# Two recurrent layers with a residual sum: a new order of work on every engine, and layer 1's bias as the bias operand of tanh

### Which function is being tuned?

```python
# layer 0, for every sequence b, time s, feature h
f = sigmoid(x @ W_f.T + b_f);  i = sigmoid(x @ W_i.T + b_i)
f_n, i_n = f / (f + i + EPS), i / (f + i + EPS)
log_c = cumsum(log(f_n + EPS), axis=time)                 # so exp(log_c) is a running product
scaling = exp(log_c[last] - log_c_shifted_by_one)         # a product over the steps from s to the end
hidden = cumsum(scaling * i_n * (x @ W_h.T + b_h), axis=time) + exp(log_c) * cond
x = x + hidden
# layer 1: a plain recurrent layer over the result
xp = x @ Wx + b
for t in range(64):  h = tanh(xp[:, t] + h @ Wh);  out[:, t] = x[:, t] + h      # h starts as cond
```

### What does the change do?

1. Layer 1's bias is no longer added by matmuls. It is loaded like the other biases into a column of `bias` and is the bias operand of every tanh. The 36 `project_bias` matmuls, the 11 small DVE operations that built their bf16 parts, a memset and two of the DMAs on ACT's queue go.
2. The tables of the recurrence are new: nearly all pieces and transposes stand in odd slots, and fillers stop in a chunk once pieces have begun. Pieces run hi parts first, so the first four of a chunk wait only for `x_hi`.
3. The order on PE, ACT and DVE in stage 1 is written out anew: gates start before W_h is transposed, the inverses go in groups (0) (1,2) (3,4) (5,6) (7) instead of (0) (1) (2,3) (4,5) (6,7), the candidates are in another order and in other banks, a gate runs its hi parts before it waits for `x_lo`. The candidate of chunk 2 is moved to `x_rows`, which needs no wait for the last inverses.
4. In stages 2 and 3 splits stand at other steps of ACT's queue, and DVE's calls are in another order.

The core of the diff:

```diff
-        CAND_ORDER = [7, 6, 5, 4, 0, 3, 1, 2]
-        CAND_BANK = [CAND, CAND, CAND, CAND, XT, CAND, 0, 2]
-        INVERTED = [(0,), (1,), (2, 3), (4, 5), (6, 7)]
-        def split_after(c):
-            if c == 0:
-                return {1: (0, 1), 5: (1, 0), 6: (1, 1)}
-            if c == 1:
-                return {4: (2, 0), 5: (2, 1)}
-            if c == 2:
-                return {0: (3, 0), 1: (3, 1), 6: (4, 0), 7: (4, 1)}
-            return {5: (c + 2, 0), 6: (c + 2, 1)} if c + 2 < NCH else {}
-        OUT_STEPS = [(), (5, 6), (2, 3), (4, 5)]
-        TRANSPOSES = [[0] * 16,
-                      [0] * 9 + [2] * 4 + [0] * 3,
-                      [0] * 3 + [2] * 4 + [0] * 9,
-                      [0] * 7 + [2] * 4 + [0] * 5]
-        PIECES = [[0] * 16,
-                  [0] * 13 + [9, 6, 9],
-                  [0] * 7 + [3] * 6 + [2] * 3,
-                  [0] + [2] * 6 + [0] * 4 + [3, 2, 3, 2, 2]]
+        CAND_ORDER = [7, 6, 5, 0, 3, 4, 1, 2]
+        CAND_BANK = [6, 6, 4, 6, 4, 0, 0, 2]
+        SPLIT_AFTER = [{0: ((0, 1),), 5: ((1, 0), (1, 1))},
+                       {2: ((2, 0), (2, 1))},
+                       {0: ((3, 0), (3, 1)), 6: ((4, 0),)},
+                       {0: ((4, 1),), 6: ((5, 0),)},
...
+        OUT_STEPS = [[], [4, 5], [3, 5], [1, 3]]
+        TRANSPOSES = [[0, 0, 0, 0, 0, 0, 0, 0, 0, 0, 0, 0, 0, 0, 0, 0],
+                      [0, 0, 0, 0, 0, 0, 4, 4, 0, 0, 0, 0, 0, 0, 0, 0],
+                      [0, 0, 0, 2, 0, 6, 0, 0, 0, 0, 0, 0, 0, 0, 0, 0],
+                      [0, 4, 0, 4, 0, 0, 0, 0, 0, 0, 0, 0, 0, 0, 0, 0]]
+        PIECES = [[0, 0, 0, 0, 0, 0, 0, 0, 0, 0, 0, 0, 0, 0, 0, 0],
+                  [0, 0, 0, 0, 0, 0, 0, 0, 0, 6, 0, 10, 0, 2, 0, 6],
+                  [0, 0, 0, 0, 0, 5, 0, 5, 0, 0, 0, 5, 0, 3, 2, 4],
+                  [0, 0, 0, 0, 0, 2, 0, 4, 0, 4, 0, 4, 0, 5, 0, 5]]
...
                     nc.scalar.activation(h_t[:, c % 2, a, cols(t)],
-                                         ps[:, 4 * (c % 2) + 2 * a + t % 2, cols(t // 2)], ACT.Tanh)\
+                                         ps[:, 4 * (c % 2) + 2 * a + t % 2, cols(t // 2)], ACT.Tanh,
+                                         bias=bias[:, 3, a:a + 1])\
                         .then_inc(h_ready, 1)
...
-            for th in range(2):
-                by_suffix_first(th)
-                product_first(th)
...
+            by_suffix_first(0)
+            product_first(0)
+            chain(0, 0, 4)
+            plus_decay(0, 0)
+            by_suffix_first(1)
+            first_layer(0, 0)
+            product_first(1)
+            x1_rest(0, 0)
+            chain(0, 4, 8)
+            plus_decay(0, 1)
+            by_suffix(6)
+            first_layer(0, 1)
+            moved_product(1)
+            x1_rest(0, 1)
+            x_sum(1)
+            chain(1, 0, 4)
+            chain(1, 4, 8)
...
+            out_sum(2, 0)
+            out_sum(2, 1)
+            x_sum(5)
+            x1_rest(4, 0)
+            x1_rest(4, 1)
+            chain(5, 0, 4)
+            chain(5, 4, 8)
+            plus_decay(5, None)
+            first_layer(5, None)
+            out_sum(3, 0)
...
-            def project_bias(c, bank, n, first=True):
-
-                a = bank // 2
-                nc.tensor.matmul(ps[:, 4 * (c % 2) + bank, n], bx_part[:, a * P:(a + 1) * P], ones[:, 0:n.stop - n.start],
-                                 start=first, stop=False, skip_group_check=True)
...
                     if slot == 15:
...
-                        for bank in (0, 2):
+                        for bank in (0, 2, 1, 3):
                             project_bank(1, bank, (0, 1), slice(0, T // 2))
...
-                idle = not transposes[slot] and not pieces[slot] and slot % 2 and slot < 2 * T - 2
+                idle = not transposes[slot] and not sum(pieces[:slot + 1]) and slot % 2 and slot < 2 * T - 2
```

More of the change, by code:

```diff
@@ new lines, in build, with moved_out @@
+        CAND_BANK = [6, 6, 4, 6, 4, 0, 0, 2]
+        PRODUCTS = [7, 6, 5, 4, 3]
+        MOVED_TO = {1: "h 1", 2: "rows 0"}
+        PLACES = {"h 1": h_t[:, 1], "den 2": den[:, 2], "den 3": den[:, 3],
+                  "rows 0": x_rows[:, 0].rearrange("p (a c) -> p a c", a=HALVES),
+                  "rows 1": x_rows[:, 1].rearrange("p (a c) -> p a c", a=HALVES)}
+        MOVED = {c: PLACES[MOVED_TO[c]] for c in MOVED_TO}
+        MOVED_ORDER = [1, 2]
+        MOVED_PRODUCTS = [1, 2]
+        def moved_out(place):
+            return max((MOVED_PRODUCTS.index(c) + 1 for c in MOVED_TO if MOVED_TO[c] == place), default=0)
@@ L308, in out_rows @@
                 act.wait_ge(o_in_psum, T // 2 * c + 2 * part + 2)
+                if c < 2 and part == 0 and moved_out(f"rows {c}"):
+                    act.wait_ge(w_moved_ready, moved_out(f"rows {c}"))
                 if c >= 2 and part == 0:
@@ new lines, in _ @@
+            product(4)
+            x_sum(0)
+            ratio(7)
+            suffixes(6)
+            i_by_den(7)
+            suffixes(7)
+            by_suffix_first(0)
[11 more added lines that the diff above has]
+            moved_product(1)
@@ new lines, in _ @@
+            out_sum(0, 0)
+            out_sum(0, 1)
+            x1_rest(2, 0)
+            x_sum(3)
+            x1_rest(2, 1)
+            chain(3, 0, 4)
+            chain(3, 4, 8)
+            plus_decay(3, None)
+            first_layer(3, None)
+            out_sum(1, 0)
+            out_sum(1, 1)
+            x_sum(4)
+            x1_rest(3, 0)
+            chain(4, 0, 4)
+            x1_rest(3, 1)
+            chain(4, 4, 8)
+            plus_decay(4, None)
+            first_layer(4, None)
@@ new lines, in _ @@
+            out_sum(2, 0)
[8 more added lines that the diff above has]
+            out_sum(3, 0)
+            out_sum(3, 1)
+            chain(6, 0, 4)
+            x_sum(6)
+            x1_rest(5, 0)
+            x1_rest(5, 1)
+            chain(6, 4, 8)
+            plus_decay(6, None)
+            first_layer(6, None)
@@ L649, in _ @@
+            out_sum(4, 0)
+            out_sum(4, 1)
+            x_sum(7)
+            x1_rest(6, 0)
+            chain(7, 0, 4)
+            x1_rest(6, 1)
+            chain(7, 4, 8)
+            out_sum(5, 0)
+            plus_decay(7, None)
+            first_layer(7, None)
+            x1_rest(7, 0)
+            out_sum(5, 1)
+            x1_rest(7, 1)
+            out_sum(6, 0)
+            out_sum(6, 1)
+            out_sum(7, 0)
             for k in range(T // 2):
@@ L677, in transpose_x, with split_products @@
                 last.then_inc(xt_in_psum, 1)
-            def split_products(to, w_hi, w_lo, c, dk, a, at, start=False, stop=False):
+            def split_products(to, w_hi, w_lo, c, a, n, parts):
                 rows = slice(a * P, (a + 1) * P)
-                for n, (w, v) in enumerate(((w_lo, x_hi), (w_hi, x_lo), (w_hi, x_hi))):
-                    last = nc.tensor.matmul(to, w[:, dk, rows], at(v[:, c, dk]), start=start and n == 0,
-                                            stop=stop and n == 2, skip_group_check=True)
-                return last
@@ L687, in all_cols @@
-            def all_cols(v):
-                return v
-            def gates(n):
+                if parts != "lo":
+                    for dk in range(HALVES):
+                        last = nc.tensor.matmul(to, w_lo[:, dk, rows], x_hi[:, c, dk], start=dk == 0, stop=False,
+                                                skip_group_check=True)
+                        last = nc.tensor.matmul(to, w_hi[:, dk, rows], x_hi[:, c, dk], start=False, stop=False,
+                                                skip_group_check=True)
```

427 lines of the change are left out of this document (229 added, 198 removed).

### What does the profiler show before the change?

The page is one execution under the profiler, slowest core; times in us unless marked ns, Lnnn a source line. Parts: engine busy times, 40 slices in busy tenths (PEclk is TensorE's granted clock), DMA queues, the critical chain, the costliest instruction groups (busy, mean ns, idle before and its releaser), DMA issues.

```text
span 226.7 us, 3325 instructions
## 1 busy us (share of the span) xinstructions
PE 202.9 (89%) x1256; PEld 172.9 (76%) x1256; DVE 157.7 (70%) x395; ACT 108.1 (48%) x237; POOL 0.7 (0%) x6
## 2 busy tenths in 40 slices
PE   7399999796998894978995999999999999999992
PEld 6388887685786682855895898889888998988991
DVE  1448577946949989998999957995968669301121
...
GB/s 122 268 209 22 88 92 77 17 74 23 0 0 0 0 3 1 0 0 0 0 3 0 0 4 34 59 46 49 0 8 87 1 95 1 93 3 36 56 26 162
DMA packets 4998, 9.99 MB, mean 44 GB/s; under 512 B 1459, under 2 KB 2934, under 8 KB 4982
## 3 DMA queue, kind: packets, MB, share of 16 engines
...
...
## 4 chain that ended last, share of the span: by engine, by line
PE 63%; DVE 17%; ACT 9%; issue 4%; DMA 3%; SPq 1%; DVEq 0%
PE ps L781 25%; PE ps L683 16%; PE ps L755 13%; DVE suf L397 5%; DMA h_t<-in_L_cond_W_h 3%; PE ps L747 3%; PE ps L790 3%; PE ps L675 2%; ACT x_hi L246 1%; ACT den L267 1%; ACT den L270 1%; DVE q_s L409 1%; ACT L259 1%; ACT L264 1%; DVE r_d L453 1%
## 5 line engine op out<-in xcount | busy, mean ns | idle before, releaser
L781 PE MATMUL ps<-h_t,wh_f 128*128 128x128 f32 x504 | 77.6, 284 | 0.0
L781 PEld LDWEIGHTS ps<-h_t,wh_f 128*128 128x128 f32 x504 | 65.0, 192 | 3.0
L298 ACT ACTIVATE h_t<-ps 128x64 f32<-128x64 f32 x128 | 28.2, 224 | 72.9 <-PE ps L781 72.8
L683 PE MATMUL ps<-x_hi,wt_lo 128*128 128x512 f32 x96 | 39.7, 413 | 8.8 <-DVE q_s L409 6.4
L683 PE MATMUL ps<-x_lo,wt_hi 128*128 128x512 f32 x96 | 38.4, 400 | 0.0
L683 PE MATMUL ps<-x_hi,wt_hi 128*128 128x512 f32 x96 | 38.4, 400 | 0.0
L683 PEld LDWEIGHTS ps<-x_hi,wt_lo 128*128 128x128 f32 x96 | 18.7, 195 | 14.3 <-DVE q_s L409 7.7
L755 PE MATMUL ps<-x_hi,wx_lo 128*128 128x256 f32 (+1 forms) x72 | 24.5, 342 | 0.0
L502 DVE TENSOR_TENSOR suf<-den,h_t 128x512 f32<-128x512 f32 x15 | 10.1, 687 | 18.1 <-ACT h_t L298 18.1
L683 PEld LDWEIGHTS ps<-x_hi,wt_hi 128*128 128x128 f32 x96 | 18.6, 194 | 4.2
L490 DVE TENSOR_TENSOR x_lo<-den,x_hi 128x512 fp32r<-128x512 f32 x16 | 10.9, 691 | 15.7 <-ACT x_hi L304 15.7
...
## 6 DMA issues: line engine op xcount, KB each, us to landing
...
```

The source lines that it names most:

```text
L298: nc.scalar.activation(h_t[:, c % 2, a, cols(t)], ps[:, 4 * (c % 2) + 2 * a + t % 2, cols(t // 2)], ACT.Tanh)\
L683: last = nc.tensor.matmul(to, w[:, dk, rows], at(v[:, c, dk]), start=start and n == 0, stop=stop and n == 2, skip_group_check=True)
L781: return nc.tensor.matmul(bank[:, :, cols(t // 2)], wh_f[:, dk, a * P:(a + 1) * P], twice, start=False, stop=dk == 1, skip_group_check=True)
```

### How fast was the old version?

| what | us |
|---|---|
| median of 3 runs (228.68 to 238.25) | 229.14 |
| the profiled execution | 228.52 |
| its span, first to last instruction | 226.7 |
| busy: PE, DVE, ACT | 202.9, 157.7, 108.1 |
| T0, the end of the first `first_layer` | 104.65 |
| first tanh of chunks 0, 1, 2, 3 | 109.23, 130.18, 145.26, 158.98 |
| first tanh of chunks 4, 5, 6, 7 | 172.47, 185.58, 198.68, 211.79 |
| last tanh pair starts | 221.18 |

### Faster or slower?

Change in run time: -10.1%.

The changed kernel takes 207.89 us (median of four runs, 205.23 to 210.46), against 232.58 for the kernel before beside it (228.68 to 238.25). The ratio, 0.8995 with a 95% interval from 0.8864 to 0.9126, counts only the executions within 1.5% of the fastest one of their kernel, two of each (205.23 and 206.56 against 228.68 and 229.14). The forecast was 207, in a range from 203 to 215.

What follows compares the result with a forecast made beforehand. DVE's queue was taken to bound stage 1 and the stretch to the release, then PE work on the tanh path. 228.52 - 9.4 (stage 1) - 5.7 (chunks 0 to 2) - 8.4 (chunks 3 to 6) + 1.6 (clock) = 206.6, forecast 207, range 203 to 215.

Steps and rivals of the forecast that it cites:

- Stage 1: Part before the recurrence: first `ratio` 1.8 us later, then DVE's 67.7 us without idle time; 9.4 us less.
- T0: Point where stage 1 ends and the recurrence begins: forecast at 95.3 us, before at 104.65.
- Chunks 0 to 2: Start of the recurrence, from T0 to chunk 3's first tanh: forecast 48.6 us, before 54.3; 5.7 us less.
- Release: DVE's `product(3)`, before which PE may not overwrite a bank: forecast 18.0 us after T0, before 19.87.
- the new wait: Chunk 1's transposes in slot 6 need chunk 0's `out_sum`: fourth tanh at T0 + 28.1, due at 25.5.
- Chunks 3 to 6: Recurrence with pieces in odd slots and no bias matmuls: 11.1 us a chunk, before 13.1; 8.4 us less.
- a bare step: Recurrence step set by S1, S2 and tanh's latency, without extra PE work on the path: 1.34 us, before 1.25.
- The operand: Layer 1's bias as an operand of each tanh: 95 ns more, within bounds of zero and 100 ns.
- The clock: PE falls to 1.2 GHz after a pause, at the release or slot 6: one fall counted, 1.6 us more.
- No wait came back in stage 1: Rival: half of stage 1's DVE idle time stays, 6 us, giving 213 us; chance 0.17.
- its own queue: Rival: in the recurrence, splits ahead in ACT's queue hold the tanh, 8 us, giving 215 us; chance 0.12.
- the clock stays up in the recurrence: Against the rival that PE stays at 1.2 GHz through chunks 2 to 6, giving 260 us; chance 0.04.

Runs made afterwards that it cites:

- the four additions: Changed kernel plus four unused 1024-column additions on DVE, in mid stage 1 or ahead of the first `ratio`: 217.58 and 210.91 us, single runs.
- the kernel with an earlier head: Changed kernel with PE's pauses filled, plus first inverse ahead of the second chunk's sigmoids and first `ratio` ahead of that chunk's split: 205.52 us.

### Why was the prediction right?

**Stage 1.** T0 was forecast at 95.3 and is 95.26. Two errors of half a us cancel in it: the first `ratio` came at 28.06, not 27.6, and DVE's work with its idle time was 67.20, not 67.7. That DVE's queue bounds is shown by the four additions: all of their time in the middle, 0.3 us in the head. The sum takes T0 as the first `ratio` and DVE's work, and the kernel with an earlier head shows where this ends: 5.9 us at the first `ratio` won nothing, since PE's gates held back the next inverse. In the changed kernel that inverse was ready just in time, with the margin of 0.3 us that the prediction had worked out.

**Chunks 0 to 2.** Release at T0 + 17.8 (forecast 18.0), chunk 1 at T0 + 21.4 (21.6), its fourth tanh behind the new wait at T0 + 27.8 (28.1), chunk 3 at T0 + 48.4 (48.6). In sum -5.95 for -5.7. The way of the changed kernel was right, but not why the kernel before took longer: an estimated 1.7 us of the difference was the fall of its clock behind the release, and the prediction, whose window there ends at 124.52, put all of it down to the order.

**Chunks 3 to 6.** Forecast 11.1 us each, measured 11.15. That work in an even slot is added to the step (0.24 for two pieces, not the 0.33 of the prediction), the 1.34 of a bare step and the 0.09 of the operand are each seen in a run.

**The operand.** Forecast 95 ns, measured 89. It is paid where the step is bare, 1.2 us from chunk 3 on, and hidden where PE has four or more pieces. The Trainium skill, "ScalarE: Activation LUTs", section "What ACT_TABLE_LOAD costs", gives 93 ns for such an operand; the trace agrees within 4 ns.

**The clock.** This is the term that was mis-sized. I counted one fall, +1.6 us; the profiled execution had none, and without that term the sum is 205.0 for a measured 205.23. Another execution of the same program lost 1.3 us to a late rise at the start and 2.0, 1.6 and 0.4 us to three falls. The price of 1.6 for a fall was about right where PE sets the time. The places were not: of the two pauses that I had looked at, slot 6 had a fall and the release had none, and the way to chunk 0, the start and stage 1 were not in the sum. The median of four runs came out at 207.89 because the executions differ, near my one fall; that is luck, a mean over cases and not a mechanism that I had right. The prediction treated as one number what is a spread of some 5 us.

**The rivals.** No wait came back in stage 1 (idle 0.36 us), tanh waits for PE and not for its own queue from chunk 3 on, and the clock stays up in the recurrence (1.00 from chunk 3 to the last tanh).
